# Expert steps of a routed feed-forward layer: seven matmul widths for gate and up, a second tile that is skipped where empty, transposes ahead of the down products

**Trace summary.** One profiled execution on the slowest core, in us unless ns is written; L12 is line 12 of the kernel. 1 busy time (PEld: TensorE's weight loads), 2 busy tenths in 40 slices (PEclk: granted clock), 3 DMA queues, 4 the chain that ended last, 5 costly groups with the idle time before them and its releaser, 6 DMA issues.

```text
span 590.1 us, 11465 instructions
## 1 busy us (share of the span) xinstructions
PE 518.4 (88%) x2669; PEld 390.9 (66%) x2670; DVE 306.1 (52%) x809; ACT 187.9 (32%) x398; POOL 301.2 (51%) x251
## 2 busy tenths in 40 slices
PE   0599899998998999899999699997999999999920
PEld 0345435455355555788999588986899999999810
DVE  8822847458378222443555255554455555555424
ACT  0021122111131110333445245553355444445310
POOL 7001006747657674036677465666456655766550
PEclk9899999898999999899999799999899999999975
DMA  6845948759632432387999779998699989988569
GB/s 192 248 133 200 374 151 273 244 155 303 210 138 104 153 113 102 114 202 173 215 231 244 171 185 246 240 264 201 124 264 250 235 199 248 244 196 207 88 144 323
DMA packets 87766, 119.50 MB, mean 203 GB/s; under 512 B 12480, under 2 KB 73648, under 8 KB 87664
## 3 DMA queue, kind: packets, MB, share of 16 engines
q1 hardware_dynamic: 53152, 52.03, 29.3%
q0 software_dynamic: 22032, 32.85, 26.7%
q10 hardware_dynamic: 12480, 33.43, 18.5%
HBM read 78.88 MB, written 39.39 MB: 200 GB/s over the span
## 4 chain that ended last, share of the span: by engine, by line
PE 81%; DVE 11%; issue 3%; DMA 3%; ACT 1%; SPq 1%; POOLq 0%; POOL 0%; DVEq 0%
PE bank L1079 28%; PE bank L1109 10%; PE bank L1110 10%; PE bank L1020 6%; PE bank L1055 5%; PE bank L941 5%; PE bank L891 5%; PE bank L1032 4%; PE bank L962 3%; DVE M L759 2%; DVE OH L754 1%; PE bank L976 1%; DVE sil L667 1%; PE bank L917 1%; DMA cw<-acc 1%
## 5 line engine op out<-in xcount | busy, mean ns | idle before, releaser
L519 POOL DMA_INDIRECT acc<-sil,sids x64 | 97.3, 1521 | 83.3 <-ACT sil L609 65.2
L502 POOL DMA_INDIRECT slot_rows<-ctok,sli x96 | 94.7, 986 | 83.0 <-DVE sli L699 53.0
L519 POOL DMA_INDIRECT acc<-OH,sids x63 | 95.7, 1520 | 63.8 <-ACT OH L609 37.6
L1079 PE MATMUL bank<-xgT,wb 128*128 128x192 f32 (+5 forms) x456 | 91.0, 354 | 9.6 <-issue 8.4
L1079 PEld LDWEIGHTS bank<-xgT,wb 128*128 128x128 f32 (+1 forms) x456 | 76.7, 195 | 17.0 <-issue 11.1
L1110 PE MATMUL bank<-wt,hh 128*128 128x256 f32 x276 | 82.1, 379 | 0.0
L855 DVE TENSOR_TENSOR hh<-sg,bank 48x384 f32<-48x384 f32 x64 | 35.6, 556 | 74.5 <-ACT sg L596 71.2
L1110 PEld LDWEIGHTS bank<-wt,hh 128*128 128x128 f32 x276 | 52.4, 190 | 7.1
L594 ACT ACTIVATE sg<-bank 128x384 f32<-128x384 f32 x64 | 31.4, 490 | 62.9 <-PE bank L1079 60.5
L609 ACT ACTIVATE OH<-bank,wcol 128x256 f32<-128x256 f32 x64 | 30.3, 473 | 52.3 <-PE bank L1110 52.3
L609 ACT ACTIVATE sil<-bank,wcol 128x256 f32<-128x256 f32 x64 | 30.3, 474 | 51.9 <-PE bank L1110 50.5
(11 more groups left out here) (178 smaller groups left out, 680.8 us busy)
## 6 DMA issues: line engine op xcount, KB each, us to landing
cw<-in_cW SPq DMA_DIRECT2D x64, 256.0 KB, 3.9
wb<-in_wblk ACTq DMA_DIRECT2D x30, 496.0 KB
cw<-slot_rows SPq DMA_DIRECT2D x94, 136.0 KB
h0T<-in_wblk ACTq DMA_DIRECT2D x15, 496.0 KB
hT<-in_wblk ACTq DMA_DIRECT2D x15, 496.0 KB
acc<-zrow POOLq DMA_DIRECT2D x2, 2432.0 KB
slot_rows<-blank SPq DMA_DIRECT2D x64, 68.0 KB, 3.8
cw<-acc SPq DMA_DIRECT2D x8, 512.0 KB, 5.9
```

The source lines that it names most:

```text
L502: pool.indirect_dma_start(slots_d, bass.IndirectOffsetOnAxis(sli[:, g % 2, k, t:t + 1], 0), ctok[:, g % 2, t, :], None, bounds_check=SLOTS ...
L519: pool.indirect_dma_start(acc[u % 2], bass.IndirectOffsetOnAxis(sids[0:rows, u % SR, j:j + 1], 0), yo[u % UE][0:rows, j, :], None, compute ...
L1079: ins = mm(bank[o][0:m, lo:hi], w(b, c), xgT[u % UE][:, c, lo:hi], start=c == 0, stop=c == DC - 1)
```

**Starting point.**

| what | value |
|---|---|
| median of 3 runs | 587.6 us (587.53 to 587.93) |
| profiled execution: time, span | 591.79 us, 590.1 us |
| PE busy | 518.4 us, 88% of the span |
| DVE, ACT, POOL busy | 306.1, 187.9, 301.2 us |
| chain that ended last | PE 81%, DVE 11%, issue 3%, DMA 3% |
| L1079, gate and up, in passes | x456 + x228 + x204 |
| L1110, second half of a down tile, in passes | x276, two for each tile: 138 tiles |
| L1055, transposes | x276, two for each tile: 138 tiles |
| L519, scatters | x64 + x63 = 127, 1.52 us each |

**Computes.**

```python
# _L1_ffn_ref: E = 64, D = 256, F = 176, N = 2048 tokens, C = 384
scores = softmax(x @ gate_w.T); topk_w, topk_idx = top_k(scores, 6)
...
buf = zeros((E, C, D)).at[se, pos_c].add(where(valid, x[st], 0))
g = einsum('ecd,efd->ecf', buf, w_gate)
u = einsum('ecd,efd->ecf', buf, w_up)
eo = einsum('ecf,edf->ecd', silu(g) * u, w_down)
gathered = eo[se, pos_c] * (sw * valid)[:, None]
y = zeros_like(x).at[st].add(gathered)
return y + shared_swiglu(x)
```

**Patch.** TensorE now compares the row count itself. Gate and up run in one of seven widths (128, 160, 192, 224, 256, 320, 384), found by nested branches, with code of its own for each width. An expert of at most 128 rows has one tile transposed and one down tile computed. The transposes of expert e + 2 stand ahead of the down products of e - 1. `facts` holds the count of rows in place of a number of half tiles, and so loads and scatters compare with rows; their tiles are as before. SyncE's and GpSimd's loops are unrolled by 8 instead of 16, the blank fills run 1 expert ahead of the loads instead of 5, and they use 8 semaphores instead of 16. TensorE's, ScalarE's and VectorE's loops stay at 16.

```diff
-UN = 16
+UN = 8
...
-LOOPS = E // UL - 1
-AHEAD = 5
-SIZES = [n * H for n in range(1, CAP // H + 1)]
-
-
-SIZE, UNUSED, LANDED = range(3)
+ULD = 8
+AHEAD = 1
+
+
+USED, UNUSED, LANDED = range(3)
 READ = 4
+WIDTHS = [128, 160, 192, 224, 256, 320, CAP]
...
-            with nc.allow_low_precision(reason="counts up to 5 are exact"):
-                v.reduce_sum(facts[:, SIZE, :], more[:, :, :].rearrange("p i e -> p e i"), AX.X).then_inc(s_flags, 1)
+            v.tensor_scalar(facts[:, USED, :], unused[:, :], 1.0, None, ALU.max).then_inc(s_flags, 1)
...
                     pe.wait_ge(s_xv, e)
                 pe.sem_inc(s_tick, 1)
-                with pe.If(size > 3):
+                with pe.If(used > P):
+                    with pe.If(used > 2 * P):
+                        for c in range(DC):
+                            turn(c, 2)
+                    with pe.Else():
+                        pe.sem_inc(s_tick, 1)
                     for c in range(DC):
-                        turn(c, 2)
+                        turn(c, 0)
+                        turn(c, 1).then_inc(s_xp, 1)
                 with pe.Else():
-                    pe.sem_inc(s_tick, 1)
-                for c in range(DC):
-                    turn(c, 0)
-                    turn(c, 1).then_inc(s_xp, 1)
+                    for c in range(DC):
+                        turn(c, 0).then_inc(s_xp, 1)
 
             def step(e, u, first=False):
                 b = u % UE
 
-                def gate_up(lo, hi, told):
-
-                    for o, w, m in ((2, g_first, FR), (4, rest, CU + FT), (3, u_first, FR)):
-                        for c in range(DC):
-                            ins = mm(bank[o][0:m, lo:hi], w(b, c), xgT[u % UE][:, c, lo:hi], start=c == 0, stop=c == DC - 1)
-                        if told:
-                            ins.then_inc(s_gu, 1)
-
                 start(e, u)
-                size = get(SIZE, e, u)
+                used = get(USED, e, u)
                 pe.wait_ge(s_wb[b], (32 // UE) * (e - b + UE))
                 if isinstance(e, int) and e == E - 1:
                     pe.wait_ge(s_xs, e + 1)
@@ -1089,18 +1084,29 @@
                 if not first:
                     pe.wait_ge(s_hh, 2 * e)
                 pe.sem_inc(s_tick, 1)
-                with pe.If(size > 3):
-                    gate_up(2 * P, CAP, False)
-                with pe.Else():
-                    pe.sem_inc(s_tick, 1)
-                with pe.If(size > 2):
-                    gate_up(0, 2 * P, True)
-                with pe.Else():
-                    gate_up(0, P + H, True)
+
+                def gate_up(n):
+                    for o, w, m in ((2, g_first, FR), (4, rest, CU + FT), (3, u_first, FR)):
+                        for c in range(DC):
+                            ins = mm(bank[o][0:m, 0:n], w(b, c), xgT[u % UE][:, c, 0:n], start=c == 0, stop=c == DC - 1)
+                        ins.then_inc(s_gu, 1)
+
+                def by_widths(widths):
+
+                    if len(widths) == 1:
+                        gate_up(widths[0])
+                        return
+                    mid = len(widths) // 2
+                    with pe.If(used > widths[mid - 1]):
+                        by_widths(widths[mid:])
+                    with pe.Else():
+                        by_widths(widths[:mid])
+
+                by_widths(WIDTHS)
+                if not (isinstance(e, int) and e >= E - 2):
+                    tokens(e + 2, u + 2)
                 if not first:
                     down(e - 1, u - 1)
-                if not (isinstance(e, int) and e >= E - 2):
-                    tokens(e + 2, u + 2)
 
             def down(e, u):
 
@@ -1109,18 +1115,21 @@
                     mm(o, hh[:, u % 2, 0, j * P:(j + 1) * P], down_first(u % UE), start=True, stop=False)
                     return mm(o, hh[:, u % 2, 1, j * P:(j + 1) * P], wt[u % UE], start=False, stop=True)
 
-                size = get(SIZE, e, u)
+                used = get(USED, e, u)
                 if u == E - 1:
                     pe.wait_ge(s_hh, 2 * e + 2)
                 pe.wait_ge(s_ys, 2 * e + 1)
                 pe.wait_ge(s_yv, e + 1)
                 pe.sem_inc(s_tick, 1)
-                tile(0).then_inc(s_dp, 1)
-                with pe.If(size > 3):
-                    tile(2)
+                with pe.If(used > P):
+                    tile(0).then_inc(s_dp, 1)
+                    with pe.If(used > 2 * P):
+                        tile(2)
+                    with pe.Else():
+                        pe.sem_inc(s_tick, 1)
+                    tile(1).then_inc(s_dp, 1)
                 with pe.Else():
-                    pe.sem_inc(s_tick, 1)
-                tile(1).then_inc(s_dp, 1)
+                    tile(0).then_inc(s_dp, 2)
```

More of the change, by code:

```diff
@@ L178, in program @@
         last_wait = sb("last_wait", [P, 2], I32)
-        more = sb("more", [P, len(SIZES) - 1, E])
         sids = sb("sids", [P, SR, TJ], I32)
@@ L291, in program, with by_pieces @@
         s_out = sem("output_stored")
-        def by_pieces(eng, size, work, done):
-            with eng.If(size > 1):
+        def by_pieces(eng, used, work, done):
+            with eng.If(used > P):
                 work(0, P)
-                with eng.If(size > 2):
+                with eng.If(used > P + H):
                     work(1, P)
-                    with eng.If(size > 3):
-                        with eng.If(size > 4):
+                    with eng.If(used > 2 * P):
+                        with eng.If(used > 2 * P + H):
                             work(2, P)
@@ L309, in by_pieces @@
             with eng.Else():
-                with eng.If(size > 0):
+                with eng.If(used > H):
                     work(0, P)
@@ L314, in by_pieces, with notes @@
                 eng.sem_inc(done or s_tick, 32)
-        def notes(eng, shift=1):
+        def notes(eng, shift=1, ul=UL):
             known = {}
@@ L324, in get, with all_steps @@
                         facts[0:1, what, bass.ds(e - lead, READ)], engines=[eng.engine],
-                        skip_runtime_bounds_check_because="a count of conditions, or a row number clamped to the table by the minimum with CAP")[1]
+                        skip_runtime_bounds_check_because="a count of rows clamped to 1 to CAP, or a row number clamped to the table by the minimum with CAP")[1]
                 return known[what, u - lead][lead]
             def start(e, u):
-                if u == (LOOPS * UL + shift if isinstance(e, int) else shift):
+                if u == ((E // ul - 1) * ul + shift if isinstance(e, int) else shift):
                     known.clear()
             return get, start
-        def all_steps(eng, step, shift=1):
+        def all_steps(eng, step, shift=1, ul=UL):
             for e in range(shift):
                 step(e, e, first=True)
[L339 to L342, removed]
+            loops = E // ul - 1
+            with eng.Fori(0, loops) as i:
+                for u in range(shift, ul + shift):
+                    step(i * ul + u, u)
+            for e in range(loops * ul + shift, E):
                 step(e, e)
@@ L402, in _ @@
             sp.wait_ge(s_flags, 2)
-            get, start = notes(sp, 0)
+            get, start = notes(sp, 0, ULD)
             def fill(e, u):
@@ L415, in load @@
                     sp.dma_start(xg[0:rows, u % UE, j, :], slots_d[bass.ds(e * SPACED + j * P, rows), :]).then_inc(s_xg[u % UE], 16)
-                size = get(SIZE, e, u)
+                used = get(USED, e, u)
                 sp.wait_ge(s_unused[u % UN], (16 // UN) * (e - u % UN + UN))
                 sp.sem_inc(s_tick, 1)
-                by_pieces(sp, size, load, s_xg[u % UE])
+                by_pieces(sp, used, load, s_xg[u % UE])
             def rows_free(e):
@@ L439, in step @@
                     loads(e + UE + 3, u + UE + 3)
-            all_steps(sp, step, 0)
+            all_steps(sp, step, 0, ULD)
             for j in range(2):
@@ L506, in _ @@
             pool.wait_ge(s_flags, 3)
-            get, start = notes(pool, 0)
+            get, start = notes(pool, 0, ULD)
             def scatters(e, u):
@@ L520, in scatter @@
                                             yo[u % UE][0:rows, j, :], None, compute_op=ALU.add).then_inc(s_acc[u % 2], 16)
-                size, landed = get(SIZE, e, u), pool.value_load(facts[0:1, LANDED, bass.ds(e, 1)], min_val=16, max_val=16 * (TJ * E + TJ))
+                used, landed = get(USED, e, u), pool.value_load(facts[0:1, LANDED, bass.ds(e, 1)], min_val=16, max_val=16 * (TJ * E + TJ))
                 pool.wait_ge(s_acc[u % 2], landed)
@@ L526, in scatters @@
                 pool.sem_inc(s_tick, 1)
-                by_pieces(pool, size, scatter, None)
+                by_pieces(pool, used, scatter, None)
             def step(e, u):
@@ L531, in step @@
                 scatters(e, u)
-            all_steps(pool, step, 0)
+            all_steps(pool, step, 0, ULD)
```

(9 more changed lines are left out.)

**Forecast.** The prediction took TensorE, busy for all of 450 to 500 us, to set the expert loop's pace. Savings of 20, 7 and 5 us made 32 us, of which 17 us was kept: 571 us, range 559 to 586 us.

**Effect.** Run time went up by 1.8%.

The changed kernel takes 599.41 us (594.12 to 605.58, 10 runs) beside 587.77 us (585.75 to 590.49, 10 runs) for the kernel before: a ratio of 1.0178, 95% interval 1.014 to 1.0215. It is slower. The ratio is one of means, and leaves out one execution of the changed kernel, 605.58 us, that was in a slower state.

The account below looks back on a forecast made before the run.

Parts of the forecast that it names:

- 32 us of TensorE work goes: Expert loop: narrower gate and up, fewer down tiles and transposes save 20 us, 7 us and 5 us by expert width.
- All on the path: Expert loop: all 32 us of TensorE work removed was claimed to lie on the path that sets the time.
- about 3.3 us of chained work per expert, which floors short steps: VectorE in the expert loop: its chained work per expert, about 3.3 us, was claimed to limit how short steps get.
- I keep 17 us of 32: Whole kernel: of 32 us of TensorE work removed, 17 us was expected to show as saved time, giving 571 us.
- three limits named for the other 15 us: Expert loop: DMA engines 96% busy, GpSimd scatters of 1.52 us each, VectorE's 3.3 us chain per expert would limit the saving.
- 3 us for the longer code: TensorE's loop: seven arms lengthen its code; 3 us charged, citing 4.92 us of issue time at the loop's turn.
- The order of transposes and down moves no work: TensorE's step: putting transposes ahead of down products was claimed to move no work; no time was charged.
- The strongest way to the other side: Most steps: skipped arms' code arrives late, stalling 0.6 us or more, 38 us against 32 us, near 594 us; slower: chance 0.13.

**Why the prediction was wrong.**

I forecast 571 us (559 to 586), faster; the kernel took 599.41 us, 1.8% slower.

**The main cause.** TensorE's column work was not what paced the steps that the change shortens. In each step gate and up feed ScalarE and VectorE; TensorE waits for VectorE's last product before it starts the next gate and up, and its tests stand behind that wait. In a 192-wide step of the kernel before, that chain takes 4.28 us: 3.33 us from the start of gate and up to the end of VectorE's product, and 0.95 us from there to the next gate and up. The column work of the step is 4.11 us. The change takes 29.3 us of column work out of the expert loop (293.4 to 264.1 us between experts 1 and 63), 19.3 us of it from 27 steps that are left with less than 4.0 us each, and puts more tests on TensorE's path. These 27 steps took 116.3 us before and take 122.6 us after. Time that no column work covers rises by 38.5 us (16.9 to 55.4 us). Away from the loop's turns, the 27 steps with less than 4.0 us of column work take 4.67 us (15 steps, mean work 3.23 us) and 4.37 us (12 steps, mean work 3.79 us); steps of 4.11 us took 4.20 us in the kernel before.

How the 38.5 us divide is an estimate. In the changed kernel the product of VectorE ends 3.13 us after the start of a 160-wide gate and up (446.39 to 449.52 us), and at the least 2.92 us after a 128-wide one. With the 0.88 us that the kernel before needs behind it at best in a 192-wide step, the chain comes to 3.8 us for 128 columns, 4.0 us for 160 and 4.2 us for 192; the shortest step measured took 3.64 us. Held to 3.8, 4.0 and 4.2 us by width, or all to 4.2 us, the 58 steps lose 14 or 20 us. The rest is left for the added tests and for the new places where TensorE waits. No run took the wait away or made VectorE's part shorter, so this division is not shown by an experiment.

That a test by itself can cost this much is shown: the kernel before with one test more in each step, never true, between TensorE's wait and gate and up, took 606.1 us (ratio 1.0256), and over 24 matmuls that never run 620.08 us (ratio 1.0478). The work, the order and the other engines were untouched. In three 192-wide steps of the first of these, gate and up start 1.24 or 1.25 us after VectorE's product, whether 1.43, 0.80 or 0.84 us have passed since the transposes began; and in 58 of 58 steps (experts 2 to 62 but the three behind a turn or the loop's end) TensorE's wait ends at most 0.15 us after that product. It does so in 56 of them in the kernel before and in 46 in the changed kernel. The same test behind gate and up, where no such wait stands before it, cost nothing that can be measured (590.47 beside 588.86 us, ratio 1.0014). Seven widths lose against three: with three widths (192, 256, 384) and all else as changed, the kernel took 592.7 us (ratio 1.0039), with 17.8 us more column work.

**"32 us of TensorE work goes": right.** The trace has eleven experts of at most 128 rows and ten above 256, as read from the counts before, and a 320-wide gate and up takes 3.23 us where it took 3.92 us. It is 29.3 us between experts 1 and 63.

**"All on the path": this is the step that failed.** I took the work of the array for the pace because TensorE showed as busy for all of 450 to 500 us, and read an ordinary step as 4.28 us without a gap. It has one: the ends of matmuls are modelled, and from start to start the step's column work is 4.11 us (four transposes are 0.44 us of work, and gate and up came after 0.50 us). Those small gaps were the chain over VectorE. I named it, as "about 3.3 us of chained work per expert, which floors short steps", but left out TensorE's own wait and tests behind it, which make it 4.28 us, and gave it no price of its own. Of the changed kernel's 58 steps away from the turns, eight have less than 3.3 us of column work, but 35 have less than 4.2 us. The tests were not priced at all.

The Trainium skill, "Advanced Engine Details and Errata", section "Control Flow Timing", gives about 51 ns for a branch taken always and 108 ns for a compare-and-branch. The trace's records of the added test are longer, 202 to 231 ns, and with the jump and the semaphore that go with it the test cost 0.24 us a step in the measured time; the measurement decides.

**"I keep 17 us of 32": two of the three limits named for the other 15 us were not it.** From 450 to 500 us the DMA engines were at 0.95 and 227 GB/s, as before (0.96 and 231), and GpSimd's scatters took 1.52 us each, as before; from 270 to 580 us the list of TensorE's waits names neither. VectorE was the third, and its chain is the floor just told, though the waits of TensorE are put down to it for only 3.4 us between 270 and 580 us, and to "issue" for 18.5 us: the tests behind a wait end last.

**"3 us for the longer code": about right where it was charged.** It was read from the loop's turn, and the steps around the two turns hold 16.5 us of uncovered time after the change and 12.6 us before (8.3 and 9.2 us in the two kernels that have only one empty test more). The first turn's idle time grew from 4.92 to 6.16 us. The rest of the 38.5 us lies in ordinary steps, where the trace points to waits and tests rather than length: with a test over nothing in each step, the 58 steps away from the turns hold 20.8 us of uncovered time, and with the same test over 24 matmuls 24.0 us. The skipped matmuls cost 14.0 us in all, and 10.8 us of that around the turns, with the instruction queue's packets up from 43 to 67. The Trainium skill, "Runtime: NRT & Kernel Launch", section "Instruction fetch mechanics", says that instructions are refilled in 16 KiB blocks, and that a taken branch whose target is not in the current window has to wait for a fetch. The trace agrees on the block (1.21 MB in 74 packets); whether the longer idle times at the turns are such waits, no run here tells.

**"The order of transposes and down moves no work": true, and no argument.** With the down products first again, and all else as changed, the kernel took 594.96 us (ratio 1.005, against 1.0178): the order costs some 7.5 us. With the transposes first, TensorE waits at them for VectorE's copy of the transposes before: in a 160-wide step the copy ends at 311.19 us and the transposes start at 311.98 us, 0.40 us later than gate and up alone would have them.

**The strongest way to the other side came near in its number, and by luck.** It spoke of a stall of 0.6 us or more in most steps, 38 us against 32 us, and 594 us. The sums measured are 38.5 us and 29.3 us. But I blamed code that comes late from busy DMA engines, while a test over no code at all, with no more fetches (43 packets in both), already costs 14.8 us, and 10.8 of the 14.0 us of skipped code fall on two turns and not on most steps. I gave it, and all else on that side, a chance of 0.13.

**The change of the other engines' loops was not priced.** SyncE's and GpSimd's loops unrolled by 8 and fills one expert ahead help: with 16 and 5 again the kernel took 604.22 us (ratio 1.0279). Why is not shown.

**What to carry to other kernels.**

A busy share of 100% does not show that an engine's work is the pace. Take the length of a step from start to start, and hold it against the column work; a small steady rest is the sign of a chain over other engines. Then follow the chain: from the start of the matmuls to the end of what TensorE waits for next, and from there to the matmuls again. Work taken out of a step that such a chain holds saves little: here the steps with less than 4.0 us of work took 4.37 to 4.67 us on average.

Before adding a run-time test, look at which wait it stands behind. Between a wait that ends late and the matmuls, every test is paid; behind matmuls just issued, here 2 us of them, one test cost nothing that can be measured. An idle time that the profile calls "issue" can hide such a wait, so look for the other engine's last instruction beside it. Whether the tests of this kernel could all stand ahead of the wait was not tried.

**What was not expected of the hardware.**

- One run-time test on TensorE costs 0.24 us a step between the wait for VectorE's product and gate and up, and nothing measurable (1.0014, 0.9978 to 1.0051) behind 2 us of matmuls. Its own record is 202 to 231 ns.
- TensorE showed as busy for all of 50 us, while its sequencer stood at a wait in the steps: in the kernel with one test more the wait's record has a median of 1976 ns from 500 to 570 us.
- Code that is jumped over is not free, but its price is mostly at the loop's turn: 24 matmuls skipped in each step cost 14.0 us, 10.8 us of them in the four steps around two turns. The first turn's idle time was 6.89 us with them and 3.09 us without.
- Loops of engines that are not the bottleneck moved TensorE's: with identical TensorE code, its uncovered time was 61.5 or 55.4 us, as SyncE and GpSimd fetched 59 or 26 blocks of instructions. Their fills differed too, and the cause is open.
- A turn of TensorE's loop costs more than its idle time. In the kernel before, the first 256-wide group after 4.92 us of idle time took 5.19 us instead of 2.76 us. From 330 to 346 us the mean granted clock was 0.79, between its levels of 2.4 and 1.2 GHz, where it was 1.00 in the 50 us from 280 to 330 us.
